# First gated layer opened with one plain pair of tiles, token sums from float32 copies

## What was changed

M's blocks become 2|4|4|4, so M's tiles 2 and 3 are seven-product units too. After each turned token tile ScalarE writes a float32 copy of it (`keep`, into `x_half`), and TensorE's next turn into that bank waits for the copy; VectorE makes the four token sums from these copies in two halves of the tokens. The orders of ScalarE, VectorE and GpSimd in the opening block and its down stage are rearranged, and GpSimd's low part of the attention's mixing matrix (`mix_rest`) moves to the end of M's second block. The core of the diff:

```diff
-    blocks = [Block("M", 0, 4, False), Block("M", 4, 3, False), Block("M", 7, 3, False), Block("M", 10, 4, True),
+    blocks = [Block("M", 0, 2, False), Block("M", 2, 4, False), Block("M", 6, 4, False), Block("M", 10, 4, True),
...
+OPENING = {"M": 2, "F": 4}
...
-    return layer in "MF" and tile >= 4
+    return layer in "MF" and tile >= OPENING[layer]
...
 # GpSimd
                 for p in range(b.straight // 2 if b.gated else 0):
-                    if p == 0 and b.pending is not None and b.pending.layer == "SSD":
-                        mix_rest()
-                    if p == 1:
-                        prepare(b.layer, 4)
-                        prepare(b.layer, 5)
+                    if p == b.straight // 2 - 1:
+                        if p == 0:
+                            wait(pool, "xn_done", b.norm0)
+                        prepare(b.layer, b.straight)
+                        prepare(b.layer, b.straight + 1)
                         for i in range(2):
                             split_lo(b, i)
...
                         rest_of(*own)
+                        if b.layer == "M" and b.first == OPENING["M"]:
+                            mix_rest()
                         prepare(*heir(b.layer, b.units[-1].tile + 1))
                 elif not b.attention:
+                    if b.opening:
+                        lo_up(b.layer, b.straight)
                     for i in range(2, 4) if b.opening else ():
                         split_lo(b, i)
                     if b.opening:
-                        rest_of(b.layer, 4)
-                        rest_of(b.layer, 5)
-                        prepare(b.layer, 6)
+                        lo_sums(b.layer, b.straight)
+                        rest_of(b.layer, b.straight + 1)
+                        prepare(b.layer, b.straight + 2)
 # ScalarE
+            def keep(j, tile, bk):
+
+                act.wait_ge(S["xT_lo_done"], j + 1)
+                copy(x_half[tile // 4][:, :, tok(tile % 4)], bank[bk][:, :].rearrange("p (k n) -> p k n", k=KD), "x_kept")
...
             def sum_hi(b, i):
-                wait(act, f"xs_sum{i}", 1 + (b.layer == "F"))
+                wait(act, "xs_sum4", 2 * (1 + (b.layer == "F")))
                 if i == 4:
-                    copy(halves(xT_hi, 0, 1), halves(part4, 0, 1), "xs_hi_done4")
+                    wait(act, "up_mm", b.group1)
+                    copy(halves(xT_hi, 0, 1), quarters(part[3][:, :, :]), "xs_hi_done4")
                 else:
+                    if i == 3:
+                        wait(act, "xs_lo_done4", 1 + (b.layer == "F"))
                     copy(xs_hi[i - 1][:, :, :], part[i - 1][:, :, :], f"xs_hi_done{i}")
...
                 hi_down(b, p)
...
-                if b.opening and p == 1:
-                    for i in range(1, 4):
-                        sum_hi(b, i)
                 last = g + 2
                 activate(b, last, 0)
                 if last_pair:
                     for i in range(2):
                         split_hi(b, i)
+                    sum_hi(b, 1)
+                    act.wait_ge(S["up_mm"], last + 1)
+                    hi_up(b.layer, b.straight)
+                    hi_sums(b.layer, b.straight)
+                    sum_hi(b, 2)
...
                 activate(b, last + 1, 1)
...
                     for i in range(2, 4):
                         split_hi(b, i)
                     sum_hi(b, 4)
+                    hi_up(b.layer, b.straight + 1)
+                    hi_sums(b.layer, b.straight + 1)
+                    sum_hi(b, 3)
...
-                if b.opening:
-                    for tile in (4, 5):
-                        hi_up(b.layer, tile)
-                        hi_sums(b.layer, tile)
 # VectorE
+            def x_sums(b, half):
+
+                wait(dve, "x_kept", b.norm0 - (0 if half else NT // 2))
+                even, odd = (x_half[half][:, :, :].rearrange("p k (q e n) -> p k e q n", q=2, e=2)[:, :, e] for e in range(2))
+                one, two, three, four = (quarters(x[:, :, :])[:, :, 2 * half:2 * half + 2, :] for x in part)
+                done = 2 * (b.layer == "F") + half + 1
+                dve.tensor_tensor(one, odd[:, 0:2], even[:, 0:2], ALU.subtract).then_inc(S["xs_sum1"], 1)
+                dve.wait_ge(S["xs_sum1"], done)
+                dve.tensor_tensor(two, odd[:, 2:4], one, ALU.subtract).then_inc(S["xs_sum2"], 1)
+                dve.tensor_tensor(three, odd[:, 2:4], odd[:, 0:2], ALU.subtract)
+                dve.wait_ge(S["xs_sum2"], done)
+                dve.tensor_tensor(four, even[:, 2:4], two, ALU.subtract).then_inc(S["xs_sum4"], 1)
...
             def pair(b, p, pending=None):
                 g = b.group0 + 4 * p
-                if b.opening and p == 1:
-                    x_sums(b)
+                last = p == b.straight // 2 - 1
+                if last and p:
+                    for half in range(2):
+                        x_sums(b, half)
                 product(b, g, 0, 2 * p, 0)
-                if b.opening and p == 1:
-                    x_third(b)
                 if pending is not None:
                     evac_pending(pending)
                 product(b, g + 1, 1, 2 * p + 1, 0)
-                if b.opening and p == 1:
+                lo_down(b, p)
+                if last and not p:
+                    x_sums(b, 0)
+                product(b, g + 2, 0, 2 * p, 1)
+                if last:
+                    if not p:
+                        x_sums(b, 1)
                     x_rest(b, 1)
                     x_rest(b, 2)
-                lo_down(b, p)
-                product(b, g + 2, 0, 2 * p, 1)
-                if b.opening and p == 1:
-                    x_rest(b, 3)
                 product(b, g + 3, 1, 2 * p + 1, 1)
...
                         down_mid(b, tile, tile % 2)
-                        if tile == 0:
-                            x_fourth(b)
+                        if tile == 1:
+                            x_rest(b, 4)
                         if tile == 3:
-                            x_rest(b, 4)
+                            x_rest(b, 3)
 # TensorE
             def turn(j, u, bk, evacuated=None):
...
                 wait(pe, "xT_lo_done", j - 1 if evacuated is None else evacuated)
+                wait(pe, "x_kept", j - 1 if evacuated is None else evacuated)
```

More of the change, by code:

```diff
@@ L185, in sevens @@
 def sevens(layer, tile):
-    return layer in "MF" and tile >= 4
+    return layer in "MF" and tile >= OPENING[layer]
 def seven_use(layer, tile):
     slot = tile % 2
-    return tile // 2 - 2 if layer == "M" else 5 + tile // 2 - 2
+    return tile // 2 - 1 if layer == "M" else 6 + tile // 2 - 2
 def build_program(nc, t):
@@ L317, in build_program @@
     wd_lo, e_t = place("wd_lo", [MAXT, D], F32R, at=e)
-    xs_hi, xs_lo, part, rest = ([None] * 3 for _ in range(4))
+    xs_hi, xs_lo, part = ([None] * 3 for _ in range(3))
     e = e_t
@@ L322, in build_program @@
         xs_lo[i], e = place(f"xs_lo{i}", [2, HALF], F32R, at=e)
-        rest[i], _ = place(f"rest{i}", [2, HALF], at=e)
+    x_half = [place("x_half0", [KD, HALF], at=mix_at + KD * D * 4)[0], place("x_half1", [KD, HALF], at=e)[0]]
+    for i in range(3):
         xs_hi[i], e = place(f"xs_hi{i}", [2, HALF], F32R, at=e)
-    part4, _ = place("part4", [KD, T], at=xT_lo_at)
-    rest4, _ = place("rest4", [KD, T], at=xT_hi_at)
+    part.append(place("part3", [2, HALF], at=e - 2 * HALF * 4)[0])
     up_odd = [None, None]
@@ L362, in build_program @@
         consts pads small_split dve_step pool_step
-        xn_done tr_mm xT_hi_done xT_lo_done
+        xn_done tr_mm xT_hi_done xT_lo_done x_kept
         ex_hi ex_lo e2_mm e2_hi e2_lo xl_mm xl_hi xl_lo p1_mm p1_done conv_tap conv_done conv_silu dtT_mm dtT_done dt_mm dt_v dt_exp
@@ L368, in build_program @@
         aged_done state_done o_mm
-        sums0 sums1 ux_hi0 ux_hi1 ux_lo0 ux_lo1 pool_sum xs_sum1 xs_sum2 xs_sum3 xs_sum4 xs_hi_done1 xs_hi_done2 xs_hi_done3 xs_hi_done4
+        sums0 sums1 ux_hi0 ux_hi1 ux_lo0 ux_lo1 pool_sum xs_sum1 xs_sum2 xs_sum4 xs_hi_done1 xs_hi_done2 xs_hi_done3 xs_hi_done4
         xs_lo_done1 xs_lo_done2 xs_lo_done3 xs_lo_done4
@@ L966, in _ @@
                 y_top(c)
+                if c >= 4:
+                    keep(c - 4, c - 4, 7)
             def activate(b, g, par):
@@ L1038, in pair @@
                         evac_hi(i, i, 6 + i % 2)
+                    for i in (NT - 4, NT - 3):
+                        keep(i, i, 6 + i % 2)
                 elif pending is not None:
@@ L1046, in pair @@
                         evac_hi(b.norm0 - 2 + u, NT - 2 + u, (6 if ssd else 4) + u)
+                    for tile in range(NT - 2 if ssd else NT - 4, NT):
+                        keep(b.norm0 - NT + tile, tile, (4 if tile >= NT - 2 and not ssd else 6) + tile % 2)
                 hi_down(b, p)
@@ L1170, in _ @@
                             evac_hi(b.norm0 + tile, tile, 6 + tile % 2)
```

(12 more changed lines are left out.)

## The computation

```python
# layer M, after the mixer
h2 = rmsnorm(h, ln2_w)
mlp = silu(h2 @ gate_w.T) * (h2 @ up_w.T) @ down_w.T
return res + mlp
# layer F
up = jnp.einsum('td,fd->tf', xf, W_up)
gate = jax.nn.silu(jnp.einsum('td,fd->tf', xf, W_gate))
y = jnp.einsum('tf,df->td', gate * up, W_down)
```

## Where the time went without the edit

| | before |
|---|---|
| median of 3 runs (lowest to highest) | 715.18 us (715.06 to 715.46) |
| the profiled execution's own time | 714.86 us |
| its span | 713.1 us |
| PE busy | 691.9 us (97%), 3122 matmuls |
| PEld busy | 559.2 us (78%) |
| DVE busy | 433.1 us (61%) |
| ACT busy | 313.5 us (44%) |
| POOL busy | 331.8 us (47%) |
| mean granted TensorE clock | 0.994 |

### Its profile

How to read it: one execution, slowest core, us unless ns; L and a number is a source line. 1 busy time by engine, 2 the same in 40 slices (tenths; PEclk the granted TensorE clock), 3 DMA queues, 4 the chain that set the end, 5 groups by cost and what they waited for, 6 DMA issues and landing times.

```text
span 713.1 us, 8599 instructions
## 1 busy us (share of the span) xinstructions
PE 691.9 (97%) x3122; PEld 559.2 (78%) x3122; DVE 433.1 (61%) x796; ACT 313.5 (44%) x520; POOL 331.8 (47%) x271
## 2 busy tenths in 40 slices
PE   5999999999999999999999999999999999999993
PEld 4778867778888888888888878888888887888882
DVE  6689847996795433434465498343446774353666
ACT  4366486744333533524535243351544446532022
POOL 1110289844887474783540496567444104625000
PEclk9999999999999999999999999999999999999997
DMA  8998001000101111201200201120121001210012
GB/s 310 376 244 208 1 27 63 1 1 30 60 30 59 45 59 43 92 30 60 88 30 1 71 23 43 57 89 30 29 70 63 30 1 31 84 35 1 0 41 78
DMA packets 17177, 46.99 MB, mean 66 GB/s; under 512 B 2288, under 2 KB 2544, under 8 KB 16112
## 3 DMA queue, kind: packets, MB, share of 16 engines
q1 hardware_dynamic: 16272, 40.16, 16.5%
q0 software_dynamic: 864, 6.29, 4.2%
HBM read 44.35 MB, written 2.10 MB: 65 GB/s over the span
## 4 chain that ended last, share of the span: by engine, by line
PE 88%; DVE 8%; issue 2%; ACT 1%; DMA 0%; POOL 0%; ACTq 0%; SPq 0%; DVEq 0%
PE bank L1805 27%; PE bank L1807 27%; PE bank L1806 27%; PE bank L1827 2%; DVE wd_lo L1560 1%; DVE rest L1589 1%; PE bank L1914 1%; DVE xs_lo L1619 1%; PE bank L1940 1%; PE bank L1938 1%; DVE hT L1551 1%; PE bank L1863 1%; PE bank L1856 1%; PE bank L1855 1%; DMA raw<-in_w_in 0%
## 5 line engine op out<-in xcount | busy, mean ns | idle before, releaser
L1805 PE MATMUL bank<-xT_hi,up_hi 128*128 128x512 f32 x390 | 155.0, 397 | 8.7 <-DVE xT_lo L1301 7.9
L1807 PE MATMUL bank<-xT_hi,up_lo 128*128 128x512 f32 x390 | 152.9, 392 | 0.0
L1806 PE MATMUL bank<-xT_lo,up_hi 128*128 128x512 f32 x390 | 152.6, 391 | 0.0
L542 POOL TENSOR_TENSOR up_lo<-raw,up_hi 128x1024 fp32r<-128x1024 f32 (+1 forms) x35 | 75.4, 2161 | 137.9 <-ACT up_hi L740 137.9
L1805 PEld LDWEIGHTS bank<-xT_hi,up_hi 128*128 128x128 f32 x390 | 73.7, 189 | 26.3 <-DVE up_lo L1294 7.9
L1806 PEld LDWEIGHTS bank<-xT_lo,up_hi 128*128 128x128 f32 x390 | 73.7, 189 | 15.9 <-issue 0.5
L1807 PEld LDWEIGHTS bank<-xT_hi,up_lo 128*128 128x128 f32 x390 | 73.6, 189 | 15.9
L654 POOL TENSOR_TENSOR h_lo<-hT,h_hi 128x1024 fp32r<-128x1024 f32 (+3 forms) x38 | 67.5, 1805 | 26.1 <-ACT h_hi L740 26.1
L1805 PE MATMUL bank<-wd_hi,h_hi 128*128 128x512 f32 x200 | 78.4, 392 | 0.1
L1807 PE MATMUL bank<-wd_hi,h_lo 128*128 128x512 f32 x200 | 78.1, 390 | 0.0
L1806 PE MATMUL bank<-wd_lo,h_hi 128*128 128x512 f32 x200 | 77.9, 390 | 0.0
(11 more groups left out here) (255 smaller groups left out, 1488.0 us busy)
## 6 DMA issues: line engine op xcount, KB each, us to landing
raw<-in_up_M SPq DMA_DIRECT2D x14, 512.0 KB, 3.4
wps<-in_wp POOLq DMA_DIRECT2D x6, 1024.0 KB, 12.0
raw<-in_up_F SPq DMA_DIRECT2D x11, 512.0 KB, 3.3
raw<-in_down_M SPq DMA_DIRECT2D x6, 512.0 KB, 3.6
raw<-in_w_in SPq DMA_DIRECT2D x5, 512.0 KB, 8.0
raw<-in_down_F SPq DMA_DIRECT2D x5, 512.0 KB, 3.6
raw<-in_up_E SPq DMA_DIRECT2D x10, 256.0 KB, 2.6
x_f<-in_xT SPq DMA_DIRECT2D x4, 512.0 KB, 7.8
```

Of the source, the lines that this page charges most:

```text
L542: pool.tensor_tensor(dst, src, hi.bitcast(F32), ALU.subtract).then_inc(S[f"w_lo{slot}"], 1)
L1805: pe.matmul(out, s_hi, m_hi, start=first, stop=False, skip_group_check=onto)
L1806: pe.matmul(out, s_hi, m_lo, start=False, stop=False, skip_group_check=onto)
L1807: return pe.matmul(out, s_lo, m_hi, start=False, stop=last, skip_group_check=onto)
```

## Measured

Run time stayed within half a per cent, up by 0.41%.

The changed kernel took 718.70 us (median of 5 runs, 717.52 to 720.15) where the kernel before took 715.18 us: a ratio of 1.0041, 95% interval 1.0026 to 1.0055. The ratio is estimated from all the runs of both kernels; the two medians alone differ by 3.5 us, 0.49%. It is slower by 0.41%, about 2.9 us by the ratio. The profiled execution took 718.70 us, with a span of 716.7 us.

What follows compares the result with a forecast made beforehand. The prediction took TensorE to bound the kernel, with no idle slice around the change. Likeliest was 4 us lost against 2.7 us gained, giving 716.5 us, range 712.8 to 720.0.

Steps and rivals of the forecast that it cites:

- The gain: First layer (M), two tiles turned from plain to seven-product: 12 matmuls of 0.227 us go from TensorE, 2.7 us gained.
- The loss at down tile 4: Opening block's down stage in M: TensorE waits for the low part of the second token half, 2 to 4 us lost.
- a chain of 11.0 us: M's opening block: third group's product, token sums, copies, rests, fourth product, split, GpSimd's low part; 10.9 us of cover, no slack.
- Contention of VectorE and GpSimd: M's opening block: GpSimd's work beside VectorE's sums and rests slows them; a rest had taken 2.82 us instead of 1.2.
- The loss at the bank shared with the first unit: After M's opening down stage: late VectorE releases the bank the first seven-product unit shares with it, 0 to 2 us more.
- The copies on ScalarE: Extra ScalarE copies for the token sums: claimed to fall into ScalarE's idle time; no loss was given for them.

## Looking back

### Why the prediction was right

The measured outcome first: the kernel became 0.41% slower because the down stage of M's opening block, halved to 48 matmuls, no longer covered the work that stood in front of it. In VectorE's and ScalarE's program order the last product of the opening pair and the split of the second token half come after eight token sums, two copies of them and two rests (the low parts of the sums). That product started at 189.66 us, some 5.8 us after TensorE had finished its group of matmuls. TensorE waited 3.11 us for it at the fifth of the stage's eight token tiles (down tile 4), and behind the stage 1.03 us for a bank that VectorE emptied late. With the old blocks put back and the new sums kept, both waits were absent. With the order alone altered, all operations kept, the two waits fell to 0.49 us together; layer M, from the first matmul of its opening pair to the first turn of its result, took 215.63 us instead of 219.49; and the kernel took 714.11 us, 0.27% under the kernel before (95% interval 0.10 to 0.44%).

The forecast was slower, at 716.5 us, with a range of 712.8 to 720.0; measured were 718.70 us. The direction and the place of the main loss were forecast with their reason; that the sizes fit is in part luck, as the terms show:

- The gain was given as 12 matmuls of 0.227 us, 2.7 us. The 12 matmuls went, but the term is a little large: a plain tile takes 10.88 us (two groups, whose products in the kernel before start 5.44 us apart), a seven-product unit 9.69 us (203.87 to 213.56 us on VectorE's timeline of the changed kernel), so two tiles save 2.38 us. The price was read from a row of 88 matmuls in 20.00 us, of which two reach across an end and 86 start inside; that stretch holds units, whose matmuls start 0.231 us apart. 0.227 us is right for a plain tile only (10.88 us by 48).
- The loss at down tile 4 was given as 2 to 4 us: 3.11 us. The forecast set a chain of 11.0 us, from the pair's third product over sums, copies and rests to GpSimd's low part, against 10.9 us that TensorE has to do meanwhile. The links were named rightly: from that product's start at 180.82 us to TensorE's restart at 192.39 us it took 11.57 us, which makes 0.7 us of the wait. The other 2.4 us were lost before the chain began, and the forecast put them at nothing: it took the third product to start on time, as in the kernel before (21.92 us after the pair's first matmul), and it started after 24.33 us.
- Contention of VectorE and GpSimd was foreseen, with a price from a rest of 2.82 us instead of 1.2, but as a delay inside that chain. There it was small: the first rest took 1.23 us and the second 1.95. It struck ahead of the chain, in the four half-size sums in front of the third product, which took 5.9 us in all instead of 2.7. With four of GpSimd's weight sums moved earlier those sums took 0.68 us each and the wait at tile 4 was 1.36 us, so contention is part of the chain's length, and the order is what put that length on TensorE's path. The Trainium skill, "GPSIMD Engine Reference", section "Key points", states that GpSimd shares its SBUF interfaces with VectorE and contends with VectorE instructions that have two SBUF inputs. The trace agrees: half-size sums took 0.68 us alone and up to 2.77 us beside GpSimd, while products with one input in PSUM kept to 0.67 to 0.69.
- The loss at the bank shared with the first unit was given as 0 to 2 us: 1.03 us. M together came out as 4.14 us of waits against 2.38 us saved; the marks show +1.92 us.
- The second gated layer was left out of the sum, and that was the miss: its blocks stay, but a product there that stood behind five full-size operations (9.5 us) now stands behind eight half-size sums (10.3 us), TensorE waits 0.86 us for it, and the stretch from M's end to the router took 0.68 us more. With the old blocks put back and the new sums kept, both layers showed such a wait (0.85 us each), and with half the sums moved behind that product the stretch took 1.15 us less.
- The copies on ScalarE were said to fall into its idle time, and the trace bears it out where they meet TensorE: ahead of the pair's first group TensorE waits 0.65 us for the turned tokens where it waited 0.63, and at the last turn 0.20 us in both.

Of the 2.2 us between the likeliest time and the measured one, M is 0.6 us (1.9 lost instead of 1.3) and the stretch behind it 0.7; the profiled execution also reached M's pair 0.99 us later than that of the kernel before, and no run shows that the change causes this.

### What to carry to other kernels

When a stage is cut to save work on the bounding engine, count what the other engines hide behind it, and add up the longest chain in program order, engine by engine: an operation that the bounding engine needs soon must not be queued behind one that it needs late. If the chain does not fit, move the late work behind the early one; here two changes of order turned 0.4% lost (about 3 us) into 0.3% won (about 2 us) with the same operations. Moving work in time can shift contention to another place instead of removing it, so look at all waits of the bounding engine after such a move, not only at the one that was aimed at.

### What the runs showed of the hardware

Matmuls of the same shape (128x512) pass at 0.227 us in a plain tile (its products start 5.44 us apart, for 24 matmuls) and at 0.231 us in a seven-product unit (9.69 us for 42). Some of a unit's matmuls read every second stretch of 128 tokens, and some add to a bank that another engine has read in between; whether either of these is the reason was not tried.

The clock fell in some executions only. After 16 narrow matmuls (16x8) in front of the router, three of the six traces show about eight matmuls at 0.43 us each, half the pace, before it rises again, and three don't; eight times the 0.2 us between the two paces make 1.6 us where it falls. The rows are busy time by stretch, first of the kernel with M's order altered, then of the changed kernel; the granted clock is the number behind the five engines.

```profile
620.00:632.00 12.00, 12.00 (x54) 9.77 (x53) 5.64 (x14) 3.44 (x6) 2.75 (x3) 0.86 0.27 88
```

```profile
620.00:632.00 12.00, 12.00 (x62) 9.96 (x61) 4.30 (x13) 4.58 (x7) 6.69 (x5) 1.00 0.31 89
```

Eight matmuls fewer stand in the row of the same 12 us at a mean clock of 0.86 (1.2 GHz for a part of the stretch, 2.4 GHz for the rest). The times fit: with M's order alone altered, six executions with a mean clock of 0.995 took 713.54 to 714.13 us and four with 0.992 took 715.87 to 716.44. With F's order altered too, the six with 0.992 took 713.85 to 714.47, so at an equal clock the two kernels do differ, though their medians do not. Together with the start of the kernel, where M's first pair begins at 155.03 to 156.49 us in the six traces, this is why single times of these kernels differ by a microsecond or two, and why the marks inside the trace were needed beside the medians.
